# A four-layer graph network on one core: clears between scatters, a written-out output phase, and a reordered aggregation

## The diff under test

In the key phase and in the output phase GpSimd clears a tile of 128x256 after each scatter and waits for the clear before it begins the next one but one. The output phase is written out for all 25 blocks, with eight buffers in place of five, takes its indices from the columns directly, and lets VectorE finish a block after the sums of the next. In the aggregation SyncE issues half of the transfers of the end sums, ahead of its block loads, ScalarE issues the two row transfers before its last copy, TensorE no longer waits for those two, and the sigmoid of a block comes two blocks after its widening.

```diff
@@ keys
+        IDLE, s_idle = sb("idle", [P, 256]), sem("idle")
...
             for c in range(T):
                 eng.indirect_dma_start(out=t["maps"], ...).then_inc(s_map1, 16)
+                if c:
+                    eng.wait_ge(s_idle, c)
+                nc.gpsimd.memset(IDLE[:, :], 0.0).then_inc(s_idle, 1)
@@ aggregate
+        s_rows_in = sem("rows_in")
+        def end_sums(eng, tiles):
+            for j in tiles:
+                for s in range(2):
+                    eng.dma_start(ENDT[j:T:J, s, :], PART[2 * j + s:2 * j + s + 1, 0:BLOCKS, :]).then_inc(s_endt, 16)
...
         def _(eng):     # SyncE
+            eng.wait_ge(s_part, BANKS)
+            end_sums(eng, range(J // 2))
             stream(eng, (load, 0), *([(store_sel, 2)] if first else []), (store, 3))
...
                                 # VectorE
-            eng.wait_ge(s_endt, 16 * (2 * J + 2))
+            eng.wait_ge(s_rows_in, 32)
             v.tensor_tensor(NEW[:, :, :], PN[0:T, :, :], ENDT[:, 2:4, :], ALU.add).then_inc(s_new, 1)
...
                                 # ScalarE
+                if n == BANKS - 1:
+                    eng.wait_ge(s_ms, BLOCKS)
+                    for s, row in enumerate((0, P - 1)):
+                        eng.dma_start(ENDT[:, 2 + s:3 + s, :], keep["src"][row:row + 1, :, 0:C]).then_inc(s_rows_in, 16)
                 eng.wait_ge(s_part_pe, n + 1)
...
             eng.wait_ge(s_part, BANKS)
-            for j in range(J):
-                for s in range(2):
-                    eng.dma_start(ENDT[j:T:J, s, :], PART[2 * j + s:2 * j + s + 1, 0:BLOCKS, :]).then_inc(s_endt, 16)
-            eng.wait_ge(s_ms, BLOCKS)
-            for n, row in enumerate((0, P - 1)):
-                eng.dma_start(ENDT[:, 2 + n:3 + n, :], keep["src"][row:row + 1, :, 0:C]).then_inc(s_endt, 16)
+            end_sums(eng, range(J // 2, J))
...
-            stream(eng, (widen, 0), *([(squash, 1)] if sigmoid else []))
+            stream(eng, (widen, 0), *([(squash, 2)] if sigmoid else []))
...
                                 # TensorE
-            eng.wait_ge(s_endt, 16 * (2 * J + 2))
+            eng.wait_ge(s_endt, 16 * 2 * J)
@@ edge_outputs
+    RING, BANKS = 8, 2
...
-            def write(b, g):
-                wait(eng, s_ix, b + 1)
-                wait(eng, s_out_in, b + 1)
-                carry_waits(eng, w)
+            for b in range(BLOCKS):
+                g = b % RING
+                eng.wait_ge(s_out_in, b + 1)
                 for j in range(J):
-                    eng.indirect_dma_start(out=out, out_offset=bass.IndirectOffsetOnAxis(ap=IX[:, g, j:j + 1], axis=0),
+                    m = b * J + j
+                    eng.indirect_dma_start(out=out, out_offset=bass.IndirectOffsetOnAxis(ap=k["out_s_ix"][:, m:m + 1], axis=0),
                                            in_=SZ[:, g, j, :], in_offset=None,
                                            bounds_check=N - 1, oob_is_err=False).then_inc(s_out[g], 16)
-            stream(eng, (write, 0))
+                    if m:
+                        eng.wait_ge(s_idle, m)
+                    nc.gpsimd.memset(IDLE[:, :], 0.0).then_inc(s_idle, 1)
...
-            stream(eng, (count_, 0), (finish, 1), (summed, 0))
+            for n in range(BLOCKS + 1):
+                if n < BLOCKS:
+                    summed(n)
+                if n:
+                    finish(n - 1)
...
-            stream(eng, (turn, 0), (product, 0))
+            for n in range(BLOCKS + 1):
+                if n < BLOCKS:
+                    turn(n)
+                if n:
+                    product(n - 1)
```

More of the change, by code:

```diff
@@ L2239, in edge_outputs @@
         sem = lambda n: ctx.semaphore("o_" + n)
[L2240 to L2248, removed]
@@ L2249, in edge_outputs @@
-        s_load = [sem(f"load{g}") for g in range(GE)]
-        s_out = [sem(f"out{g}") for g in range(GE)]
+        ACC = sb("acc", [P, RING, J, M])
+        GT = sb("gt", [P, RING, J * C])
+        SZ = sb("sz", [P, RING, J, C])
+        UP = sb("up", [P, RING, J, C])
+        CN = sb("cn", [P, RING, J, 1])
+        IDLE = sb("idle", [P, 256])
+        PT = [ctx.enter_context(nc.psum_tensor(f"o_pt{n}", [P, J, C], F32)) for n in range(BANKS)]
+        PM = [ctx.enter_context(nc.psum_tensor(f"o_pm{n}", [P, J, C], F32)) for n in range(BANKS)]
@@ L2251, in edge_outputs @@
+        s_cnt, s_tp, s_s, s_mm, s_up, s_out_in, s_idle = (sem(n) for n in "cnt tp s mm up out_in idle".split())
+        s_load, s_out = ([sem(f"{n}{g}") for g in range(RING)] for n in ("load", "out"))
         block = ctx.enter_context(nc.Block())
-        before = lambda b, g: b - (1 if g == 0 else 2)
+        uses = lambda b: b // RING + 1
         @block.sync
         def _(eng):
-            def load(b, g):
-                wait(eng, s_out[g], (b // GE) * (16 * J))
-                carry_waits(eng, w)
+            for b in range(BLOCKS):
+                g = b % RING
+                if b >= RING:
+                    eng.wait_ge(s_out[g], (uses(b) - 1) * (16 * J))
@@ L2260, in load @@
                 eng.dma_start(ACC[:, g, :, :], block_rows(t["acc"], b)).then_inc(s_load[g], 16)
-                eng.dma_start(GT[:, g, :], t["gt"][bass.ds(number(b) * P, P), :]).then_inc(s_load[g], 16)
+                eng.dma_start(GT[:, g, :], t["gt"][b * P:(b + 1) * P, :]).then_inc(s_load[g], 16)
                 eng.dma_start(SZ[:, g, :, :], block_rows(t["sz"], b)).then_inc(s_load[g], 16)
-            stream(eng, (load, 0))
         @block.gpsimd
         def _(eng):
-            def write(b, g):
-                wait(eng, s_ix, b + 1)
-                wait(eng, s_out_in, b + 1)
-                carry_waits(eng, w)
+            for b in range(BLOCKS):
+                g = b % RING
+                eng.wait_ge(s_out_in, b + 1)
@@ L2278, in _ @@
-            for g in range(GE):
-                eng.wait_ge(s_out[g], 16 * J * ROUNDS_E)
+                    if m:
+                        eng.wait_ge(s_idle, m)
+                    nc.gpsimd.memset(IDLE[:, :], 0.0).then_inc(s_idle, 1)
+            for g in range(RING):
+                eng.wait_ge(s_out[g], 16 * J * len(range(g, BLOCKS, RING)))
         @block.vector
@@ L2283, in _, with summed @@
             v = nc.vector
[L2285 to L2289, removed]
+            def summed(b):
+                g = b % RING
+                eng.wait_ge(s_load[g], uses(b) * 48)
                 v.tensor_scalar(CN[:, g, :, :], ACC[:, g, :, C:M], 1.0, None, ALU.max).then_inc(s_cnt, 1)
-                wait(eng, s_cnt, b * 2 + 1)
+                eng.wait_ge(s_cnt, b * 2 + 1)
@@ L2292, in count_ @@
                 v.reciprocal(CN[:, g, :, :], CN[:, g, :, :]).then_inc(s_cnt, 1)
[L2294 to L2302, removed]
-                v.tensor_tensor(SZ[:, g, :, :], SZ[:, g, :, :], UP[:, g, :, :], ALU.add).then_inc(s_out_in, 1)
@@ L2305, in _, with finish @@
-            stream(eng, (count_, 0), (finish, 1), (summed, 0))
+                eng.wait_ge(s_tp, b + 1)
+                v.tensor_tensor(GT[:, g, :], PT[b % BANKS][:, :, :].rearrange("p j c -> p (j c)"), GT[:, g, :], ALU.add).then_inc(s_s, 1)
+            def finish(b):
+                g = b % RING
+                eng.wait_ge(s_mm, b + 1)
+                eng.wait_ge(s_cnt, b * 2 + 2)
+                v.tensor_tensor(UP[:, g, :, :], PM[b % BANKS][:, :, :], CN[:, g, :, :].to_broadcast([P, J, C]), ALU.mult).then_inc(s_up, 1)
+                eng.wait_ge(s_up, b + 1)
+                v.tensor_tensor(SZ[:, g, :, :], SZ[:, g, :, :], UP[:, g, :, :], ALU.add).then_inc(s_out_in, 1)
@@ L2307, in _, with turn @@
+            for n in range(BLOCKS + 1):
[3 more added lines that the diff above has]
+                    finish(n - 1)
         @block.tensor
         def _(eng):
-            def turn(b, g):
-                wait(eng, s_load[g], (b // GE + 1) * 48)
-                wait(eng, s_s, before(b, g) + 1)
+            def turn(b):
+                g = b % RING
+                eng.wait_ge(s_load[g], uses(b) * 48)
+                if b >= BANKS:
+                    eng.wait_ge(s_s, b - BANKS + 1)
@@ L2312, in turn, with product @@
                 for j in range(J):
-                    last = nc.tensor.transpose(PT[g % 2][:, j, :], ACC[:, g, j, 0:C], w["ident"][:, :])
+                    last = nc.tensor.transpose(PT[b % BANKS][:, j, :], ACC[:, g, j, 0:C], w["ident"][:, :])
                 last.then_inc(s_tp, 1)
-            def product(b, g):
-                wait(eng, s_s, b + 1)
-                wait(eng, s_up, before(b, g) + 1)
+            def product(b):
+                g = b % RING
+                eng.wait_ge(s_s, b + 1)
+                if b >= BANKS:
+                    eng.wait_ge(s_up, b - BANKS + 1)
@@ L2319, in product @@
                 for j in range(J):
-                    last = nc.tensor.matmul(PM[g % 2][:, j, :], GT[:, g, j * C:(j + 1) * C], w["wlT"][:, 1, :], start=True, stop=True)
```

(4 more changed lines are left out.)

## The computation

```python
def reference(x, src, dst, edge_type_100, ...):
    deg_isqrt = jnp.maximum(jax.ops.segment_sum(jnp.ones(dst.shape), dst, num_segments=50000), 1.0) ** (-0.5)
    h = jnp.maximum(_layernorm(x), 0.0)
    x = x + _L0_gnn_ref(h, ...)   # 3 x: x + sigmoid(segment softmax attention over the edges and a self loop)
    h = jnp.maximum(_layernorm(x), 0.0)
    x = x + _L1_gnn_ref(h, deg_isqrt[:, None], ...)   # relation mix of 4 bases, segment_sum
    h = jnp.maximum(_layernorm(x), 0.0)
    x = x + _L2_gnn_ref(h, ...)   # attention with 8 heads, segment softmax
    h = jnp.maximum(_layernorm(x), 0.0)
    x = x + _L3_gnn_ref(h, ...)
    return x

def _L3_gnn_ref(features, edge_index, ...):
    ...
    seg_sum = jax.ops.segment_sum(new_h, dst, num_segments=n)
    s = (h + seg_sum) / jnp.maximum(cnt, 1.0)
    return jnp.concatenate([features, s], axis=-1) @ W_lin.T + b_lin
```

## The kernel as it stood

| what | value |
| --- | --- |
| median of three runs | 3954.9 us (3952.79 to 3956.05) |
| time of the profiled execution | 3923.35 us |
| its span | 3921.4 us |
| TensorE busy | 2263.7 us (58%) |
| VectorE busy | 2282.0 us (58%) |
| GpSimd busy | 2157.8 us (55%) |
| ScalarE busy | 1610.7 us (41%) |

### Profiler output for the unedited kernel

One profiled execution on the slowest core, in us unless ns is written; L12 is line 12 of the kernel. 1 busy time (PEld: TensorE's weight loads), 2 busy tenths in 40 slices (PEclk: granted clock), 3 DMA queues, 4 the chain that ended last, 5 costly groups with the idle time before them and its releaser, 6 DMA issues. The chain is left out here.

```text
span 3921.4 us, 53964 instructions
## 1 busy us (share of the span) xinstructions
PE 2263.7 (58%) x12833; PEld 1777.4 (45%) x12833; DVE 2282.0 (58%) x8009; ACT 1610.7 (41%) x3565; POOL 2157.8 (55%) x2121
## 2 busy tenths in 40 slices
PE   1035899999898565465565567754526443344333
PEld 1023676676677554364464444434425332233222
DVE  4154999999898785334345378866575333333233
ACT  0005999999997573223323322324411222122100
POOL 3618765575564332581185255546500588888755
PEclk9998999999999786577577588887756666666665
DMA  2140122332231454651663733333304333333253
GB/s 64 27 181 20 44 90 87 100 103 87 87 92 39 133 157 116 161 139 42 186 174 87 203 95 99 87 98 81 90 16 118 109 74 64 75 74 65 51 145 117
DMA packets 569029, 380.48 MB, mean 97 GB/s; under 512 B 51389, under 2 KB 511942, under 8 KB 568386
## 3 DMA queue, kind: packets, MB, share of 16 engines
q1 hardware_dynamic: 510050, 329.99, 28.7%
q0 software_dynamic: 56000, 46.29, 6.4%
q10 hardware_dynamic: 2720, 1.23, 0.2%
HBM read 249.08 MB, written 153.32 MB: 103 GB/s over the span
## 5 line engine op out<-in xcount | busy, mean ns | idle before, releaser
L1309 POOL DMA_INDIRECT p_a<-t_d,k_map_ix x300 | 309.1, 1030 | 291.3 <-DMA p_a<-t_d 241.1
L807 POOL TENSOR_TENSOR a_rs<-a_ve,w_neg_half 128x16 f32<-128x16 f32 x113 | 330.1, 2922 | 241.7 <-DVE a_ve L743 227.7
L833 ACT ACTIVATE a_nr<-a_xb,a_nm,a_rs 128x128 f32<-128x128 f32 x882 | 369.9, 487 | 26.1 <-POOL a_nm L809 26.1
L2064 POOL DMA_INDIRECT e_a<-t_d,e_ix x200 | 210.4, 1052 | 277.1 <-DMA e_a<-t_s 219.2
L895 PE MATMUL a_ps<-w_ident,a_nr 128*128 128x128 f32 x1568 | 245.6, 280 | 128.8 <-DVE a_xb L754 47.3
L903 PE MATMUL a_ps<-a_ht,w_aug 128*128 128x512 f32 x588 | 312.7, 616 | 2.4 <-DVE a_ht L710 2.4
L895 PEld LDWEIGHTS a_ps<-w_ident,a_nr 128*128 128x128 f32 x1568 | 179.9, 143 | 277.0 <-issue 244.5
L1431 PE MATMUL p_pm<-w_aug,p_ht 128*128 128x130 f32 (+1 forms) x1600 | 277.1, 343 | 7.6 <-ACT p_ht L1392 3.8
L710 DVE TENSOR_TENSOR a_ht<-a_ps,a_ht 128x512 f32<-128x512 f32 x294 | 201.5, 686 | 134.7 <-ACT a_ps L848 111.0
L1431 PEld LDWEIGHTS p_pm<-w_aug,p_ht 128*128 128x128 f32 x1600 | 261.4, 250 | 21.4 <-ACT p_ht L1392 11.9
L1789 PE MATMUL c_pq<-layer_src,c_sel 128*128 (+1 forms) x800 | 194.3, 420 | 124.7 <-ACT c_sel L1760 72.2
(11 more groups left out here) (358 smaller groups left out, 6449.0 us busy)
## 6 DMA issues: line engine op xcount, KB each, us to landing
t_s<-p_a SPq DMA_DIRECT2D x100, 256.0 KB
c_a<-t_d SPq DMA_DIRECT2D x100, 256.0 KB
t_d<-c_a SPq DMA_DIRECT2D x100, 256.0 KB
a_xa<-in_x SPq DMA_DIRECT2D x98, 256.0 KB
out<-a_xb SPq DMA_DIRECT2D x98, 256.0 KB, 2.0
p_a<-t_s SPq DMA_DIRECT2D x75, 256.0 KB
p_a<-t_d SPq DMA_DIRECT2D x75, 256.0 KB
t_acc<-q_zt SPq DMA_DIRECT2D x3, 2171.5 KB
```

Source lines behind the costliest of these rows:

```text
L807: nc.gpsimd.tensor_tensor(RS[:, z, :], VE[:, z, :], w["neg_half"][:, None, 0:J].to_broadcast([P, LNS, J]), ALU.pow).then_inc(s_rstd.sem, 1)
L833: last = nc.scalar.activation(NR[k][:, T.at(NORM[k], 2), cols(j)], normed_rows(T, k)[:, cols(j)], ACT.Identity, bias=NM[:, T.at(1, SHORT), ...
L1309: eng.indirect_dma_start(out=A[:, g, SRC, j, :], out_offset=None, in_=t[f"d{r}"], in_offset=bass.IndirectOffsetOnAxis(ap=k["map_ix"][:, b ...
L2064: eng.indirect_dma_start(out=A[:, g, side, j, :], out_offset=None, in_=t[f"d{r}"], in_offset=bass.IndirectOffsetOnAxis(ap=IX[:, g, what, j ...
```

## Expected

With clears, the scatters were taken to set the key phase's end, blocks being done near 160 us. Savings of 58 + 2 + 12 + 2 = 74 us gave 3881 us; the prediction was 3883 us, range 3860 to 3935.

## Measured

The kernel now needs 1.8% less time.

The changed kernel takes 3883.49 us (median of 4 runs, 3879.64 to 3886.52), the kernel before in the same comparison 3953.85 us (3951.69 to 3956.05). The ratio is 0.9822, 95% interval 0.9804 to 0.9839: 70 us less. The two traces differ by less, 3921.4 against 3877.9 us of span, because the phases that nobody touched took 16 us longer in the trace after, which is their spread from one execution to the next (2970 to 2987 us in the ten traces of this study).

The account below looks back on a forecast made before the run.

Parts of the forecast that it names:

- The reading of the wait: Key phase: VectorE's wait of up to 18.86 us ahead of its coefficient copy is something back-to-back scatters hold up.
- The key phase's term: Key phase: clears free the blocks, scatters end at 207 us, next phase starts about 213 instead of 271.1: 58 us saved.
- The pace of 1.50 us per scatter: Scatters with clears: 0.17 + 1.00 + 0.33 = 1.50 us each, as for the projections' gathers.
- The output phase's term: Output phase: 100 scatters cost 150 us and end near 3909 instead of 3910.03: about 2 us saved.
- waits of up to 8 us between these scatters: Output phase: these waits between GpSimd's scatters go, and the clears take that back.
- The aggregations' term: Four aggregations: half of 5.94 us descriptor issue moves to SyncE, about 3 us each, 12 together; two-block lag 2 us.
- The caution that later block loads may eat some of the gain: Aggregations: SyncE's block loads start later, which may eat some of the 12 us; no size given.
- The strongest way to the other side: Both scatter phases: clears don't free VectorE, each grows some 20 us, aggregations' 14 us don't repay: 3981 us; slower 0.10.

## Looking back

### Why the prediction was right, and where a term was off

**The main cause.** The key phase carries most of the gain: with its clears alone the kernel became 49 us faster (ratio 0.9875, interval 0.9849 to 0.9900) of the 70 us of the whole change. Before, while GpSimd issued its scatters back to back, VectorE's copy of a block's products started later and later after TensorE had finished them, from 0.2 us in the first two blocks to 18 us and more in the sixth to ninth; it stood idle ahead of these copies for 113.5 us in all. With a clear of 128x256 behind each scatter it stands idle for 12.3 us, the loop over the blocks ends at 162 us in place of 258 us, and the next phase starts at 218 us in place of 271 us.

**The reading of the wait held.** The forecast took a wait whose named releaser was a load of another phase for something that back-to-back scatters hold up. With clears between the scatters as the only change the waits went. What came late was the semaphore by which TensorE tells VectorE of its products, 18.3 us behind the products in a block in the middle of the scatters and 0.01 us behind them once the delay was over. The copy itself never became slower, 174 to 175 ns with and without clears. By the Trainium skill's page "SBUF — State Buffer", section "Who interferes with whom", a VectorE instruction with at most one SBUF input outside the two-port modes doesn't contend with GpSimd; the trace agrees for the copy's own duration, and the time is lost before it starts.

**The key phase's term, 58 us forecast and 53.1 us in the traces.** The pace of 1.50 us per scatter, taken from the gathers of a projection, came as 1.47 us where nothing disturbed it and as 150.3 us for all 100, and the scatters set the end as forecast. Off was the way from the last scatter to the next phase: 6 us were allowed after 207 us, and it took 10.4 us after 207.6 us. Timed alone, the clears gave 49 us.

**The output phase's term, 2 us forecast and 6 us measured** with the new phase alone (ratio 0.9984, 0.9972 to 0.9996). That clears and waits cancel there was right: with the clears taken out of the otherwise changed kernel, the stretch from the last edge scatter to the end was 180.3 us against 181.5 us, although 57.8 us of unexplained waits came back on VectorE. The forecast's waits of up to 8 us between these scatters were misread: 8.12 us is VectorE's longest wait there, and between two scatters the longest is 5.01 us. The step that failed is that nothing else was counted. The rest of the new phase, written out with eight buffers and without the copy of the indices, gave what there was: without the clears, too, the stretch was shorter than the 184.9 to 190.3 us of the traces with the old phase. Which of its parts did it stays open, as none was run alone.

**The aggregations' term, 14 us forecast, 2 us measured and not told apart from none** (aggregation alone: ratio 0.9994, 0.9979 to 1.0008). The forecast gave 3 us per aggregation, 12 in all, to the end sums that two queues now issue, and 2 us to the sigmoid's lag of two blocks. The split did more than that where it acts: from the last partial sum to VectorE's sum it now takes 6.9 us in place of 12.7 us, and the four ways from the start of the phase to that sum became 18 us shorter. But the loops behind it became 6.9, 2.2, 3.5 and 1.6 us longer between the two traces. In the first one it is the lag: with the sigmoid put back to one block behind, the loop fell from 99.9 to 94.3 us (93.0 before). That is a single run, but the six traces with the lag of two all have 99.7 us or more. So the lag had the wrong sign in the forecast. The caution that later block loads may eat some of the gain was too weak: SyncE's first block load came 24 us ahead of the end sums before and 3.3 us behind their start after, and in the third aggregation TensorE's first product now waits 9.3 us in place of 5.8 us for the two row transfers issued behind the sum. That the loads are what slows these transfers was not shown by a run.

**The strongest way to the other side**, clears that don't free VectorE and only lengthen both scatter phases by 20 us, didn't happen with these clears. Its first half nearly did with others, in a single run: with the same large clear after every fourth scatter only, the idle time ahead of the copies was 112.4 us, against 113.5 us without clears, and the next phase started at 270.3 us. The forecast had only the projections, where the large clear stands behind every gather, to go by.

**The total** of 3883 us met the measured 3883.49 us to half a microsecond by luck: its terms were off in both directions, and the time it starts from moves, as medians of the kernel before were 3940 to 3954 us in the comparisons. The key phase's clears, the output phase and the aggregations, each timed alone, sum to 49 + 6 + 2 = 57 us of the 70 us; the intervals of the whole (64 to 78 us) and of the key phase alone (40 to 60 us) leave room for the rest, and what it is stays open.

### What to carry to other kernels

When an engine waits for a neighbour that the trace shows finished, and the named releaser belongs to another phase, look at what GpSimd issues meanwhile: a clear behind each indirect transfer can be worth far more than it costs, as long as the transfers aren't themselves the bottleneck of the stretch. Here it moved the end of the scatters from 187 to 208 us, but the next phase's start from 271 to 218 us. Where they are, as in the output phase here, the clears only trade waits for pace. Size and spacing have to be tried, as clears of 128x1 gave back little here and a large one in four next to nothing. Moving issues to a second queue pays at the spot, but look at what that queue did earlier meanwhile: here its block loads went from 24 us ahead of the end sums to 3 us behind their start, and the loops behind became longer, in the first by the lag of the sigmoid.

### What the hardware showed that was not expected

What is late is TensorE's semaphore. In the kernel before, a block's products end at 102.33 us by the profile, the semaphore that VectorE waits for is raised at 120.65 us, and the copy starts 0.22 us after that; once the delay is over the semaphore stands 0.01 us behind the products, and the copy again 0.22 us behind it. The other direction isn't held: TensorE's products start 0.05 to 0.06 us after VectorE's one-hot in every block but the first, with and without clears. As the profile models the end of a product, whether the products themselves finish late or only their signal is late, no record here shows.

The delay builds up and outlasts the scatters. With 0.30 us between scatters the first three copies of the kernel before wait less than 1 us, the fourth 8.39 us, and the sixth to ninth 18.3 to 19.0 us. The last scatter ended at 187.1 us, and the products of the next block, which began only at 189.3 us, were still copied late: VectorE waited 7.04 us, until 197.94 us. With a clear of 128x256 behind every scatter, and so 0.50 us between two of them, VectorE waits at most 0.54 us ahead of any copy of the changed kernel. What a pause of that length would do without the clear, no run here shows.
